# Half of the edge sort moved beside the first gather, x normalised in place, and W1 products for two tiles at once

**Trace summary.** The page is one execution under the profiler, slowest core; times in us unless marked ns, Lnnn a source line. Parts: engine busy times, 40 slices in busy tenths (PEclk is TensorE's granted clock), DMA queues, the critical chain, the costliest instruction groups (busy, mean ns, idle before and its releaser), DMA issues. The chain is left out here.

```text
span 6034.6 us, 79428 instructions
## 1 busy us (share of the span) xinstructions
PE 4425.4 (73%) x17851; PEld 2987.7 (50%) x17852; DVE 3389.5 (56%) x8334; ACT 2350.6 (39%) x6701; POOL 2586.3 (43%) x2713
## 2 busy tenths in 40 slices
PE   0799957676766977677766968855777777595799
PEld 0334434444444444444443445634555555495798
DVE  6898864444443554444443667456888887612222
ACT  0555633444443134444432212234555555243333
POOL 0000027777777047777775000007777777002211
PEclk9999978988887988898987989886666666797899
DMA  1000023334334123344334000024555555200110
GB/s 53 0 1 1 22 87 106 106 105 106 106 105 100 41 84 106 106 102 109 105 106 81 0 5 0 9 75 142 152 147 148 150 147 142 70 0 29 43 34 32
DMA packets 215303, 462.22 MB, mean 77 GB/s; under 512 B 66541, under 2 KB 112612, under 8 KB 214818
## 3 DMA queue, kind: packets, MB, share of 16 engines
q0 software_dynamic: 129840, 360.73, 22.4%
q1 hardware_dynamic: 85106, 97.77, 5.0%
HBM read 421.06 MB, written 37.90 MB: 76 GB/s over the span
## 5 line engine op out<-in xcount | busy, mean ns | idle before, releaser
L877 POOL DMA_INDIRECT sum_rows<-z_rows,row_of x1760 | 1664.3, 946 | 784.8 <-issue 334.2
L1498 POOL DMA_INDIRECT ge_rows<-h_rows,row x832 | 810.1, 974 | 1040.3 <-POOLq L824 787.0
L927 PE MATMUL banks<-sum_rows,sum_place 128*128 128x257 f32 x1760 | 584.3, 460 | 688.1 <-DMA sum_rows<-z_rows,row_of 469.6
L927 PEld LDWEIGHTS banks<-sum_rows,sum_place 128*128 128x128 f32 x1760 | 342.7, 215 | 937.3 <-DMA sum_rows<-z_rows,row_of 497.7
L906 ACT ACTIVATE sum_place<-iota_row,local_key 128x128 f32<-128x128 f32 x1760 | 536.2, 387 | 585.1 <-PE bank L927 585.1
L895 DVE TENSOR_TENSOR A<-banks,A 128x257 f32 x880 | 374.7, 426 | 653.6 <-PE banks L927 524.5
L416 PE MATMUL bank<-to_chunk,to_slot 128*128 128x440 f32 x1568 | 603.3, 541 | 116.9 <-ACT to_slot L385 105.4
L1555 PE MATMUL bank<-ge_rows,ge_place 128*128 128x264 f32 x1664 | 648.7, 548 | 6.3 <-DVE acc L1762 4.5
L927 PE MATMUL bank<-sum_rows,sum_place 128*128 128x257 f32 x1760 | 590.9, 463 | 1.3 <-DVE A L895 0.6
L895 DVE TENSOR_TENSOR A<-bank,A 128x257 f32 x880 | 374.7, 426 | 232.4 <-PE bank L927 115.0
L416 PEld LDWEIGHTS bank<-to_chunk,to_slot 128*128 128x128 f32 x1568 | 291.6, 191 | 426.7 <-issue 228.8
(11 more groups left out here) (398 smaller groups left out, 6571.7 us busy)
## 6 DMA issues: line engine op xcount, KB each, us to landing
sum_rows<-z_rows,row_of POOLq DMA_INDIRECT x1760, 2.7
ge_key_row<-key_rows SPq DMA_DIRECT2D x52, 512.0 KB
ge_tables<-run_tables SPq DMA_DIRECT2D x416, 32.0 KB
ge_rows<-h_rows,row POOLq DMA_INDIRECT x832
wd<-in_L_ffn_Wd SPq DMA_DIRECT2D x8, 1024.0 KB
ex_rows<-routed_rows SPq DMA_DIRECT2D x56, 130.5 KB, 2.1
h_rows<-ga_new SPq DMA_DIRECT2D x50, 136.0 KB, 1.7
z_rows<-Z SPq DMA_DIRECT2D x2, 3200.0 KB, 10.9
```

Source lines behind the costliest of these rows:

```text
L877: pool.indirect_dma_start(out=ring_rows[:, slot, 0:D], out_offset=None, in_=g["z_rows"][layer][:, :], in_offset=bass.IndirectOffsetOnAxis( ...
L927: pe.matmul(sums[k % 4][:, 0:D + 1], place[:, half % SLOTS, k, :], ring_rows[:, n % (QUADS * QUAD), :], start=True, stop=True).then_inc(su ...
L1498: pool.indirect_dma_start(out=rows[:, u % RING, k, :], out_offset=None, in_=h_rows[:, :], in_offset=bass.IndirectOffsetOnAxis(ap=row_of[:, ...
```

**Timings so far.**

| what | value |
|---|---|
| time, median of 3 | 6035.34 us (6032.13 to 6035.54) |
| the profiled execution: its time, its span | 6036.44 us, 6034.6 us |
| PE, PEld busy in the span | 4425.4 us, 2987.7 us |
| DVE, ACT, POOL busy in the span | 3389.5 us, 2350.6 us, 2586.3 us |
| granted TensorE clock, mean | 0.859 |
| first instruction and last of the sort's matmuls start at | 186.3 us, 806.2 us |
| first gather of layer 0 starts at | 858.54 us |

**Task.**

```python
def gnn(x, edge_index, W, envW, envb):            # block 1, two layers, K = 4
    row, col = edge_index[0], edge_index[1]       # row = src, col = dst
    z = x
    for l in range(2):
        weights = softmax(z @ envW[l] + envb[l], axis=-1)
        agg = scatter_mean(z[col], row, 6250)
        combined = concatenate([agg, z], axis=-1)
        outputs = einsum('nd,kdo->nko', combined, W[l]) + z[:, None, :]
        z = relu(einsum('nk,nko->no', weights, outputs))
    return z

def routed(xf, W1, b1, Wg, bg, Wd, bd):           # block 4: 1024 hidden, 8 experts
    H = gelu(xf @ W1 + b1)
    probs = softmax(H @ Wg + bg, axis=-1)
    assign = argmax(probs, axis=-1)
    # out[n] = probs[n, e] * (H[n] @ Wd[e] + bd[e]) for e = assign[n]

x = x + gnn(layernorm(x), edge_index, ...)
x = x + slice_attention(layernorm(x), ...)
x = x + graph_attention(layernorm(x), edge_index, ...)
x = x + routed(layernorm(x), ...)
```

**Change tried.** Three things.

1. The first part of the edges is still sorted in `edge_tables`, now with the row measurements beside it and the counts by destination behind it. The second part's 392 sort steps run inside the layer 0 gather, one with each of the first 400 or so gather steps; the gather of the second part waits for them. The own mixture's 50 tiles of layer 0 stand in the second 55 groups of eight, one in each.
2. `Z` is the same tile as `X`: the norm overwrites x, and the last mixture of layer 1 loads x again from its input for the residual.
3. In `hidden`, two tiles share each product with W1 (256 columns instead of 128). The four-tile loops are written out, the expert steps keep eight row buffers instead of four, and the PSUM banks of the products are used by every pair.

```diff
@@ graph_mixture
-        g["Z"] = sb("Z", [P, NT, D], ctx=c1)
+        g["Z"] = g["X"]
+        g["sorter"] = edge_sorter(g, c1)
...
-                    run_block(nc, gather_sum(g, c4, layer, own["by_tile"]))
+                    run_block(nc, gather_sum(g, c4, layer, own["by_tile"], g["sorter"]["beside"] if layer == 0 else None))
@@ edge_sorter (new; holds to_chunks, unpack, slots and place of before)
+    BEHIND, PE_BEHIND, UNPACK_AT = 8, 11, 408
...
+    def vector_beside(dve, step):
+        if 0 <= step - BEHIND < PCOLS:
+            to_chunks(dve, PCOLS + step - BEHIND)
+        if step == UNPACK_AT:
+            unpack(dve, 1)
+    def tensor_beside(pe, step):
+        if 0 <= step - PE_BEHIND < PCOLS:
+            place(pe, PCOLS + step - PE_BEHIND)
+    def scalar_beside(act, half):
+        if half < PCOLS // GROUP:
+            slots(act, PCOLS // GROUP + half)
@@ edge_tables, vector
             locate(0)
+            dve.wait_ge(g["x_loaded"], 32)
             for j in range(PCOLS):
-                to_chunks(0, j)
+                so["to_chunks"](dve, j)
+                if j % 7 == 3 and j < 7 * NT:
+                    measure_row(dve, j // 7)
+                if j == 7 * NT + 2:
+                    shift_rows()
...
+            for b in range(NT):
+                count_dst(b)
             locate(1)
-            for j in range(PCOLS):
-                to_chunks(1, j)
...
-            unpack(1)
+            dst_borders()
+            so["unpack"](dve, 0)
@@ mixture, layer 1, the last part
-            dve.scalar_tensor_tensor(out=row(X, t), in0=z, scalar=0.0, in1=row(X, t), op0=ALU.max, op1=ALU.add).then_inc(mixed, 1)
+            dve.scalar_tensor_tensor(out=row(X, t), in0=z, scalar=0.0, in1=x_in[:, slot, :], op0=ALU.max, op1=ALU.add).then_inc(mixed, 1)
@@ gather_sum
-        if beside is not None and half % 2 == 0 and half // 2 < NT:
-            beside[name](eng, half // 2)
+        if sorter is not None:
+            t = half - PSTEPS // HALF
+        else:
+            t = half // 2 if half % 2 == 0 else -1
+        if 0 <= t < NT:
+            beside[name](eng, t)
...
+            if sorter is not None and n == PSTEPS:
+                pool.wait_ge(sorter["unpacked"], 3 * PARTS)
...
                 dve.tensor_tensor(here, sums[k % 4][:, 0:D + 1], here, ALU.add).then_inc(adds, 1)
+                if sorter is not None:
+                    sorter["vector"](dve, n)
@@ hidden, tensor
-            wait_from(pe, gelu_done, (t - 1) * HC)
             for m in range(HC):
+                if m % 2 == 0:
+                    wait_from(pe, gelu_done, (p - 1) * HC + m + 2)
                 for k in range(2):
-                    mm = pe.matmul(ps[2 * u + m // 4][:, (m % 4) * P:(m % 4 + 1) * P], w1[:, k, m * P:(m + 1) * P], zT[:, u, k, :],
+                    mm = pe.matmul(ps[m // 2][:, m % 2 * 2 * P:(m % 2 + 1) * 2 * P], w1[:, k, m * P:(m + 1) * P], zT[:, p % 2, k, :],
                                    start=(k == 0), stop=(k == 1))
-                if m % 4 == 3:
-                    mm.then_inc(h_done, 1)
+                mm.then_inc(h_done, 1)
-            if not isinstance(t, int) or t > 0:
-                produce(t - 1, 1 - u)
+            if p > 0:
+                produce(2 * p - 2)
+                produce(2 * p - 1)
```

More of the change, by code:

```diff
@@ L141, in graph_mixture, with edge_sorter, to_chunks, unpack @@
                     own = mixture(g, c4, layer, "own", narrow=True)
-                    run_block(nc, gather_sum(g, c4, layer, own["by_tile"]))
+                    run_block(nc, gather_sum(g, c4, layer, own["by_tile"], g["sorter"]["beside"] if layer == 0 else None))
                 with ExitStack() as c4:
                     run_block(nc, mixture(g, c4, layer, "agg"))
+def edge_sorter(g, c):
+    sb, sem, ps, iota_row, ones = g["sb"], g["sem"], g["ps"], g["iota_row"], g["ones"]
+    GROUP, LAPS = 8, 3
+    step_row = sb("step_row", [P, PSTEPS], F32, c)
+    value = sb("value", [P, COLS], F32, c)
+    less_slot = sb("less_slot", [P, PARTS, PCOLS], F32, c)
+    chunk_of = sb("chunk_of", [P, PARTS, PCOLS], F32, c)
+    to_slot = sb("to_slot", [P, LAPS, GROUP, P], F32, c)
+    to_chunk = sb("to_chunk", [P, GROUP, PSTEPS], F32, c)
+    sorted_i = sb("sorted_i", [P, 2, PSTEPS], I32, c)
+    located, slot_far, slots_made, chunks_made, placed, unpacked, own = (
+        sem("so_" + n) for n in ("located", "slot_far", "slots_made", "chunks_made", "placed", "unpacked", "own"))
+    sort_banks = ps[4:4 + PARTS]
+    BEHIND, PE_BEHIND, UNPACK_AT = 8, 11, 408
+    def to_chunks(dve, n):
+        q, j = n // PCOLS, n % PCOLS
+        wait_from(dve, placed, n - GROUP + 1)
+        dve.tensor_scalar(to_chunk[:, n % GROUP, :], step_row[:, :], chunk_of[:, q, j:j + 1], value[:, n:n + 1], ALU.is_equal,
+                          ALU.mult).then_inc(chunks_made, 1)
+    def unpack(dve, q):
+        ch = Chain(dve, own, q * 2)
+        dve.wait_ge(placed, (q + 1) * PCOLS)
+        ch.link(dve.tensor_scalar(sorted_i[:, 0, :], sort_banks[q][:, 0:PSTEPS], PADVALUE, None, ALU.add))
+        dve.tensor_scalar(sorted_i[:, 1, :], sorted_i[:, 0, :], 13, None, ALU.logical_shift_right).then_inc(unpacked, 1)
+        ch.link(dve.tensor_scalar(sorted_i[:, 0, :], sorted_i[:, 0, :], 8191, None, ALU.bitwise_and))
+        dve.tensor_copy(g["row_of"][:, q, :], sorted_i[:, 0, :]).then_inc(unpacked, 1)
+        dve.wait_ge(unpacked, q * 3 + 2)
+        dve.tensor_scalar(g["local_key"][:, q, :], sorted_i[:, 1, :], -1.0, None, ALU.mult).then_inc(unpacked, 1)
+    def slots(act, n):
+        q, k = n // (PCOLS // GROUP), n % (PCOLS // GROUP)
+        act.wait_ge(located, 2 * q + 1)
+        wait_from(act, placed, (n - LAPS + 1) * GROUP)
+        for i in range(GROUP):
+            act.activation(to_slot[:, n % LAPS, i, :], iota_row[:, :], ACT.Abs, bias=less_slot[:, q, k * GROUP + i:k * GROUP + i + 1]).then_inc(slot_far, 1)
+        act.wait_ge(slot_far, (n + 1) * GROUP)
+        act.activation(to_slot[:, n % LAPS, :, :], to_slot[:, n % LAPS, :, :], ACT.Relu, bias=ones[:, 0:1], scale=-1.0).then_inc(slots_made, 1)
+    def place(pe, n):
+        q, j = n // PCOLS, n % PCOLS
+        if j % GROUP == 0:
+            pe.wait_ge(slots_made, n // GROUP + 1)
+        pe.wait_ge(chunks_made, n + 1)
+        pe.matmul(sort_banks[q][:, 0:PSTEPS], to_slot[:, n // GROUP % LAPS, n % GROUP, :], to_chunk[:, n % GROUP, :],
+                  start=(j == 0), stop=(j == PCOLS - 1)).then_inc(placed, 1)
+    def vector_beside(dve, step):
[9 more added lines that the diff above has]
+            slots(act, PCOLS // GROUP + half)
+    return {"GROUP": GROUP, "step_row": step_row, "value": value, "less_slot": less_slot, "chunk_of": chunk_of, "located": located,
+            "to_chunks": to_chunks, "unpack": unpack, "slots": slots, "place": place,
+            "beside": {"vector": vector_beside, "tensor": tensor_beside, "scalar": scalar_beside, "unpacked": unpacked}}
@@ L197, in edge_tables @@
     keys = g["keys"]
-    GROUP, LAPS = 8, 3
+    so = g["sorter"]
+    step_row, value, less_slot, chunk_of, located = (so[n] for n in ("step_row", "value", "less_slot", "chunk_of", "located"))
     first = sb("first", [P, PARTS, NT], F32, c)
@@ L227, in edge_tables @@
     shift = sb("ln0_shift", [P, NT], F32, ci)
-    steps_made, keyed, totals_ready, own, ranks, located, slot_far, slots_made, chunks_made, placed, unpacked, pay_ready, shifted, normed = (
-        sem("srt_" + n) for n in ("steps_made", "keyed", "totals_ready", "own", "ranks", "located", "slot_far", "slots_made", "chunks_made",
-                                  "placed", "unpacked", "pay_ready", "shifted", "normed"))
+    steps_made, totals_ready, own, pay_ready, shifted, normed = (
+        sem("srt_" + n) for n in ("steps_made", "totals_ready", "own", "pay_ready", "shifted", "normed"))
     counted = [sem(f"srt_counted{q}") for q in range(PARTS + 1)]
     stored = sem("srt_stored")
-    rank_banks, sort_banks = ps[2:4], ps[4:4 + PARTS]
+    rank_banks = ps[2:4]
     FIRST_COUNT, FIRST_RANK, RANK_EVERY = 4, 204, 3
-    FIRST_DST = 152
     with nc.Block() as block:
@@ L308, in locate @@
                 dve.wait_ge(located, 2 * q + 2)
[L310 to L322, removed]
             def shift_rows():
@@ L387, in normalise @@
-            def normalise(t):
-                act.activation(Z[:, t, :], X[:, t, :], ACT.Identity, bias=shift[:, t:t + 1], scale=rstd[:, t:t + 1]).then_inc(normed, 1)
[L390 to L400, removed]
+            for n in range(PCOLS // so["GROUP"]):
+                so["slots"](act, n)
+                if n == 44:
+                    norm_scalar(act)
@@ L402, in _ @@
+            act.wait_ge(shifted, 1)
+            for t in range(NT):
+                act.activation(Z[:, t, :], X[:, t, :], ACT.Identity, bias=shift[:, t:t + 1], scale=rstd[:, t:t + 1]).then_inc(normed, 1)
         @block.tensor
@@ L409, in _ @@
             totals(0)
[L410 to L421, removed]
```

(179 more changed lines are left out.)

31 lines of the change are left out of this document (removed).

**Predicted.** The sort was taken to hold the path up to 806 us, engines by turns, and GpSimd to pace the gather behind it. 6035 - 210 + 45 - 12 = 5858 us; predicted 5860, range 5805 to 5935.

**Effect.** The kernel now needs 2.4% less time.

| what | before | after |
|---|---|---|
| time, median of 3 | 6035.34 us | 5890.82 us (5890.07 to 5893.47) |
| ratio, 95% interval | | 0.9763 [0.9741, 0.9785] |
| span of the profiled execution | 6034.6 us | 5891.6 us |
| first gather of layer 0 starts at | 858.5 us | 615.8 us |
| `sum_rows` cleared for layer 1 at | 2171.9 us | 1933.4 us |

The kernel is 144.5 us faster. Stage by stage: 242.7 us are gained ahead of the first gather, 4.2 are given back up to the end of layer 0 (1317.6 against 1313.4 us), and 235.1 are still there when the gate stage starts.

A forecast was written before the change was run, and what follows sets the result against it.

The forecast's parts named there:

- Ahead of the gather, -210 forecast: Before the layer 0 gather: 392 sort steps, about 300 us, leave the path; VectorE work falling back leaves about -210 us.
- what falls back onto the path: VectorE work from TensorE's shadow: 50 row measurements 21 us, 50 counts 51.2 plus 4.2 us of accumulator reads, tails.
- The tails: Ahead of the gather: some 10 us on top of the row measurements and counts that fall back onto the path.
- The gather, +45 forecast: Layer 0 gather: +25 us over 440 shared steps, and perhaps +20 us in the second half.
- A shared step of 1.16 us at full clock: Gather step 0.43 us plus sort step 0.73 on TensorE; at granted clock 0.89 it makes 1.30 us, against 1.25: +25 us.
- The second half: Layer 0 gather: 50 mixture tiles in 55 half-groups instead of 100; VectorE's four products per tile stall adds, perhaps +20 us.
- The strongest way to the other side: Gather at clock 0.67: shared step 1.73 us, +210 us first half, some +65 second, ending about 6090 us; slower 0.04.
- The routed network, -12 forecast: W1 matmuls keep their columns and halve in number: 19 us saved, less a longer tail after the last pair, -12 us.
- The 19 us of savings: Routed network: W1 matmuls take 112 ns where columns need 106; 6 ns over 3,392 matmuls is 19 us.

**Why the prediction was right in direction and range, and wrong in its terms.**

The main cause of the measured outcome is that half of the edge sort left the path: 392 sort steps that took 300 us by themselves now run beside GpSimd's gathers, which keep their pace of 1.25 us. The first gather starts 242.7 us earlier, and with the routed network of the kernel before put back the changed kernel takes 5798.24 us, 240 less than the kernel before, which took 6038.5 us when it was measured beside it. The measured 5890.82 us are 92 us worse than that because the routed network's part, two tiles for each W1 product, slows the kernel.

The forecast was 5860 us, in 5805 to 5935. It was 31 us too low, from three terms whose errors partly cancel: -33 us ahead of the gather, -41 in it, and +104 in the routed network. That the measured time lies in the range is in good part luck. With the first two errors alone it would have come out near 5785 us, below the range.

**Ahead of the gather, -210 forecast, -242.7 measured.** The mechanism was right. The step that failed is the size of what falls back onto the path: row measurements 21 and counts 55 us were added up from busy times, and the tails were put at 10. The 50 counts took 47.5 us from the first start to the location behind them, since an accumulator read overlaps the next count, and VectorE was done with the first part's sort at 513 us, only 7 after the 506 at which it had gone on to the second part before, though 21 us of row measurements now stand in it. Part of them went into idle time: from 186 to 350 us VectorE had been busy 137.7 of 164 us, and was now busy 144.4. The tails came to about 3 us.

**The gather, +45 forecast, +4.2 measured.** The failed step was to take the clock of the lighter load for the heavier one. A shared step of 1.16 us at full clock was divided by the 0.89 granted before. With the sort beside it TensorE was busy 93% of the time instead of 68% and was granted 0.98, so the step took about 1.18 us (an estimate, 1.16 divided by 0.98), under the 1.25 us of a gather, and cost nothing: 427 gathers in 536 us. The second half, with a tile of the mixture in each group of eight steps, was forecast at +20 us because VectorE's products would stall the adds; 442 gathers took 554 us there, so they did not. The Trainium skill, in "TensorE: Matmul & The Clock Gate", section "What's actually happening", says that the throttled state is the default and that activity releases it. By that rule the added work raises the clock, and the trace agrees, with 0.89 before and 0.98 after. The share of busy time is not enough to tell the clock by, though. The strongest way to the other side in the forecast was a clock of 0.67, as in the graph attention, and there TensorE is busy 781 of 1050 us, 74%, more than the 68% of the gather that was granted 0.89. What differs by the traces is how it stands still. In the graph attention it waited 51 times for what ScalarE had to write first, 211.2 us in all. In the gather before, it waited 53 times for gathered rows, 122.8 us in all, and with the sort steps in between only 18 times, 16.8 us. The feared 0.67 did not come about; that the filled waits are what raised the clock fits these rows, but no run tested it apart from the added work.

**The routed network, -12 forecast, +92 measured.** This term had the wrong sign. The column arithmetic itself nearly holds: in the expert stage two tiles' W1 products take 6.9 us instead of 7.1, and where nothing else interferes that stage is 9 us shorter. (The 19 us of savings took the 6 ns above the columns off all 3,392 matmuls; the half that are left still cost about 3 ns above theirs, some 5 us in all.) The step that failed is that the forecast looked only at the matmuls. It did not look at the order in which VectorE's program serves them, though the changed code holds it, nor at the clock of the gate stage.

- 84 us, the stage order: 70.7 in the expert stage and 12.8 in the gate stage. For each pair VectorE's program consumes one product, stages a tile, consumes the other product, and stages the second tile. So it stages the second tile of the pair after next behind the consumption of the last product of the pair before, and TensorE's next transposes need that tile. The expert stage ran at 16.99 us a pair, with 2.5 us of standstill in nearly every one (63.3 us in 25 waits), where two tiles had taken 14.49. With both tiles staged before any product is consumed, and nothing else changed, the expert stage with the end fell from 481.5 to 410.8 us, the gate stage from 313.7 to 300.9, and the kernel from 5890.82 to 5806.55 us.
- About 26 us, the clock of the gate stage. With pairs, 32 matmul instructions of 8 columns follow each other there for 3.6 us instead of 16 for 1.85. TensorE was granted 0.91 in that stage instead of 1.00. With the waits removed it was busy throughout and still granted 0.92; with the same 32 parted into two runs of 16 between the W1 products it was granted 1.00, and the gate stage fell from 300.9 to 274.7 us.

With both mended, the kernel took 5780.74 us, 110 less than the changed kernel. So the pair form is worth about 17 us over the one-tile form (5798.24 us), near the 12 that were forecast, once VectorE's order and the runs of products are right. The two were measured on different chips and their intervals just touch (ratios 0.9560 to 0.9592 and 0.9591 to 0.9661), so the 17 rest on the stages too: the gate stage takes 274.7 us against 284.4, the expert stage with the end 410.3 against 419.3, and the routing between them 101.1 against 98.7. That overwriting x in place costs or gains nothing is not shown, since no run has it apart from the moved sort.

**What to carry to other kernels.**

- When a stage is paced by one engine, work of the others can move in as long as the sum on each stays under the pace. TensorE's share of that sum goes by the clock that the fuller stage will be granted, which need not be that of the emptier one: here it was 0.98 instead of 0.89. Work the sum out at both, and look at how TensorE stands still in the stage as well as for how long.
- When the unit of a software pipeline doubles, read each engine's program in order and ask, for the first thing that the next unit needs, what stands ahead of it. A staging behind the last consumption turns a pipeline into a handshake, and nothing in the busy times of the kernel before warns of it.
- Sums of busy time can overstate what serial work costs on VectorE: here 55.4 us of busy time took 47.5. Measure the pitch between starts.

**What the runs showed of the hardware that was not expected.**

TensorE can be busy throughout by the profile and still lose its full clock. In the gate stage with 32 matmul instructions of 8 columns in a row it was busy 270 of 270 us, without a wait, and was granted 0.92; the 16 of W1 products behind such a run took 5.30 to 5.51 us instead of 3.62 in half of the pairs looked at. In runs of 16 the same products were granted 1.00. The expert stage, whose second products have 256 columns and also stand 32 in a row, kept 1.00 (busy 380 of 380 us). The Trainium skill ("TensorE: Matmul & The Clock Gate", section "HAM oscillation — how this bites in real kernels") tells of a clock that falls at idle gaps between bursts of matmuls. Here the profile shows no idle gap and the clock fell all the same, and the measurement decides. What the engine did before its clock fell was weight loads with few columns behind each, and then four transposes. That the long runs of such products are the cause is shown by parting them, which only moved 16 of the 32 (and so also parts the W1 products, which kept the full clock until the long run came); how the chip counts them is not shown by these runs.
